# Pair 0 of an AdaLN/LoRA FFN kernel: the third copy, two sets of low parts, the last tile row of x and the adapters put elsewhere

**Trace summary.** One profiled execution on the slowest core, in us unless ns is written; L12 is line 12 of the kernel. 1 busy time (PEld: TensorE's weight loads), 2 busy tenths in 40 slices (PEclk: granted clock), 3 DMA queues, 4 the chain that ended last, 5 costly groups with the idle time before them and its releaser, 6 DMA issues.

```text
span 1623.9 us, 19843 instructions
## 1 busy us (share of the span) xinstructions
PE 1595.2 (98%) x7004; PEld 1300.8 (80%) x7004; DVE 1052.0 (65%) x1725; ACT 684.6 (42%) x1211; POOL 144.4 (9%) x241
## 2 busy tenths in 40 slices
PE   6899999999999999999998999999999999999999
PEld 5688888888888888877887888888888888888777
DVE  7876666666668986554547666666666787555432
ACT  6444344443445454443435344444434444444321
POOL 0010000000000132001100000000000000000011
PEclk9899999999999999999999999999999999999999
DMA  6243333333357655545543333333333754335342
GB/s 204 62 145 111 104 103 106 104 105 108 107 198 255 212 177 187 163 158 188 188 147 101 106 109 105 105 110 110 111 110 110 261 174 148 106 119 166 98 162 85
DMA packets 92613, 224.39 MB, mean 138 GB/s; under 512 B 12578, under 2 KB 14754, under 8 KB 92514
## 3 DMA queue, kind: packets, MB, share of 16 engines
q1 hardware_dynamic: 74994, 165.69, 32.5%
q0 software_dynamic: 17520, 57.42, 9.6%
HBM read 173.78 MB, written 49.28 MB: 137 GB/s over the span
## 4 chain that ended last, share of the span: by engine, by line
PE 97%; DVE 2%; SPq 0%; issue 0%; ACT 0%; DMA 0%; ACTq 0%; DVEq 0%
PE bank L1479 96%; DVE xr L974 0%; DVE w L974 0%; PE bank L1715 0%; SPq L403 0%; DMA raw<-in_a_gu 0%; DVE r_mv L1124 0%; ACT r_mv L644 0%; ACT w L644 0%; SPq L358 0%; DVE s_tmp L1010 0%; PE bank L1721 0%; DVE b_st L1054 0%; SPq L391 0%; ACT ev L644 0%
## 5 line engine op out<-in xcount | busy, mean ns | idle before, releaser
L1479 PE MATMUL bank<-xr,w 128*128 128x512 f32 x6232 | 1461.9, 391 | 25.1 <-DVE xr L974 13.5
L1479 PEld LDWEIGHTS bank<-xr,w 128*128 128x128 f32 x6232 | 1174.3, 189 | 277.5 <-ACT ev L644 12.4
L974 DVE TENSOR_TENSOR w<-raw,w 128x512 fp32r<-128x512 f32 (+1 forms) x266 | 180.5, 682 | 209.4 <-ACT w L644 209.1
L644 ACT ACTIVATE w<-raw 128x512 fp32r<-128x512 f32 (+1 forms) x266 | 164.3, 621 | 248.0 <-PE bank L1479 243.4
L974 DVE TENSOR_TENSOR w<-s_tmp,w 128x512 fp32r<-128x512 f32 x168 | 115.4, 688 | 183.3 <-ACT w L644 183.2
L644 ACT ACTIVATE ev<-bank 128x512 f32<-128x512 f32 x142 | 83.9, 597 | 251.8 <-PE bank L1479 251.5
L644 ACT ACTIVATE w<-s_tmp 128x512 fp32r<-128x512 f32 x168 | 104.9, 626 | 138.3 <-PE bank L1479 66.1
L974 DVE TENSOR_TENSOR xr<-x_tile,xr 128x512 fp32r<-128x512 f32 x216 | 151.9, 722 | 2.0 <-ACT xr L644 1.9
L644 ACT ACTIVATE xr<-x_tile 128x512 fp32r<-128x512 f32 x216 | 129.1, 617 | 4.2 <-DMA x_tile<-in_x_t 2.3
L974 DVE TENSOR_TENSOR w<-x_tile,w 128x512 fp32r<-128x512 f32 x100 | 75.1, 751 | 76.1 <-ACT w L644 75.1
L644 ACT ACTIVATE w<-x_tile 128x512 fp32r<-128x512 f32 x100 | 63.2, 632 | 143.0 <-PE bank L1479 143.0
(11 more groups left out here) (121 smaller groups left out, 895.4 us busy)
## 6 DMA issues: line engine op xcount, KB each, us to landing
raw<-in_w_stream SPq DMA_DIRECT2D x122, 512.0 KB, 3.9
x_tile<-op_d SPq DMA_DIRECT2D x140, 256.0 KB, 2.7
op_d<-t_tmp POOLq DMA_DIRECT2D x80, 256.0 KB, 3.0
op_d<-ev POOLq DMA_DIRECT2D x60, 256.0 KB, 2.3
x_tile<-in_w_stream SPq DMA_DIRECT2D x60, 256.0 KB, 4.3
raw<-in_w_stream SPq DMA_DIRECT2D x56, 256.0 KB, 3.5
b_raw<-in_b_gu SPq DMA_DIRECT2D x88, 128.0 KB, 2.6
x_tile<-in_x_t SPq DMA_DIRECT2D x32, 256.0 KB, 5.8
```

Of the source, the lines that this page charges most:

```text
L644: return ae.activation(dst, src, ACT.Copy)
L974: return ve.tensor_tensor(dst, src, high.bitcast(fp32), ALU.subtract)
L1479: return pe.matmul(ps, left, right, start=start, stop=stop, skip_group_check=True)
```

**Starting point.**

- median of three runs: 1623.95 us
- profiled execution, its own time: 1625.73 us
- its span: 1623.9 us
- TensorE busy: 1595.2 us (98%), 7004 matmuls
- VectorE busy: 1052.0 us (65%)
- ScalarE busy: 684.6 us (42%)
- mean granted clock of TensorE: 0.995 of full speed

**Task.**

```python
# layer 1: gated FFN, F = 2752, each batch with its own rank-16 adapter
gate = x @ W_gate.T + 0.5 * (x @ A_gate[i].T) @ B_gate[i].T
up   = x @ W_up.T   + 0.5 * (x @ A_up[i].T)   @ B_up[i].T
act  = silu(gate) * up
y    = act @ W_down.T + 0.5 * (act @ A_down[i].T) @ B_down[i].T
# layer 2: base product and 8 experts of rank 16, top 2 by a gate with softmax weights
out = x + y @ base_w.T + base_b + 2 * sum_e w_e * (y @ lora_A[e].T) @ lora_B[e].T
```

**Change tried.** Five edits. In super-block 0 the raw tiles of x's last tile row (kk = 3) are loaded into `t_tmp` (one tile for each of B11 to B22); the low parts of that row no longer overwrite them and are written ahead of `x_sums_first(3)`. ScalarE's `p_high(0, 1)`, which writes into tiles 2 and 3 of `t_tmp`, waits for the readers of these tiles. VectorE's low parts of T2 stand ahead of `p_low(0, 0)` and `p_low(0, 1)`. VectorE's `lo(op + 6)`, the low part of A22's weights, stands ahead of the low parts of T4. TensorE runs `adapters(0)` between `remainder(0)` and `remainder(1)`. In both super-blocks ScalarE's third copy stands ahead of `hi(op + 9)` and `hi(op + 10)`.

```diff
+        def plain_raw(s, b, kk):
+            return t_tmp[:, PLAIN.index(b)] if s == 0 and kk == HK - 1 else x_raw[b][kk]
...
-                sp.dma_start(x_raw[b][kk], x_t[c, k]).then_inc(x_full[kk][b], 16)
+                sp.dma_start(plain_raw(s, b, kk), x_t[c, k]).then_inc(x_full[kk][b], 16)
...
                 ae.wait_ge(slab_used, s * OPS + O_AGU + t + 1)
+                if s == 0 and t == 1:
+                    ae.wait_ge(t_calc[T4], HK)
+                    ae.wait_ge(x_ready[B22], HK)
                 rnd((phl2 if t else phl)[:, 0], ps_p[t][:]).then_inc(p_hi, 1)
...
                 ae.activation(X[0], X[0], ACT.Silu).then_inc(silu_done, 1)
-                hi(op + 9)
-                hi(op + 10)
                 ae.wait_ge(slab_used, op + turn(0, S3) + 1)
...
                 rnd(Z, ps_a[0][:]).then_inc(copied, 1)
+                hi(op + 9)
+                hi(op + 10)
                 hi(op + 11)
...
-                if s == 0:
+                if s == 0 and kk < HK - 1:
                     ve.wait_ge(t_calc[T4 if b == B21 else T3], kk + 1)
                     ve.wait_ge(t_calc[T2 if b == B22 else T1], kk + 1)
...
             lo(4)
+            x_plains(0, 3)
             x_sums_first(3)
-            x_plains(0, 3)
...
             calc_s4(0, 0)
+            for kk in range(HK):
+                x_sum(0, T2, kk)
             p_low(0, 0)
             p_low(0, 1)
-            for kk in range(HK):
-                x_sum(0, T2, kk)
...
                 r_low(s, 1)
+                lo(op + 6)
                 if s == 0:
                     for kk in range(HK):
                         x_sum(0, T4, kk)
-                lo(op + 6)
                 lo(op + 7)
...
                 remainder(0)
-                remainder(1)
                 if s > 0:
+                    remainder(1)
                     pe.wait_ge(out_evac, 2 * s * KT)
-                adapters(0)
-                adapters(1)
+                    adapters(0)
+                    adapters(1)
+                else:
+                    adapters(0)
+                    remainder(1)
+                    adapters(1)
```

More of the change, by code:

```diff
@@ L674, in x_plain @@
                 ae.wait_ge(x_full[kk][b], 16 * (s + 1))
-                rnd(xr[:, b, 0, kk], x_raw[b][kk]).then_inc(xp_hi[b], 1)
+                rnd(xr[:, b, 0, kk], plain_raw(s, b, kk)).then_inc(xp_hi[b], 1)
             def x_plains(s, kk):
@@ L1020, in x_plain @@
                 ve.wait_ge(xp_hi[b], HK * s + kk + 1)
-                if s == 0:
+                if s == 0 and kk < HK - 1:
                     ve.wait_ge(t_calc[T4 if b == B21 else T3], kk + 1)
                     ve.wait_ge(t_calc[T2 if b == B22 else T1], kk + 1)
-                low_part(xr[:, b, 1, kk], x_raw[b][kk], xr[:, b, 0, kk]).then_inc(x_ready[b], 1)
+                low_part(xr[:, b, 1, kk], plain_raw(s, b, kk), xr[:, b, 0, kk]).then_inc(x_ready[b], 1)
             def x_plains(s, kk):
@@ L1032, in x_sums_first @@
                     ve.wait_ge(x_full[kk][b], 16)
-                b11, b12, b21, b22 = (x_raw[b][kk] for b in PLAIN)
+                b11, b12, b21, b22 = (plain_raw(0, b, kk) for b in PLAIN)
                 ve.tensor_tensor(x_raw[T1][kk], b12, b11, ALU.subtract).then_inc(t_calc[T1], 1)
```

**Predicted.** TensorE, busy 98% of the span, was taken as the bound. 9.8 us in super-block 0 plus 5.6 in super-block 1, 15.4 off the profiled 1625.73, gave 1610.3, stated as 1610; 8-in-10 range 1607.8 to 1613.3.

**Effect.** New time over old: 0.9912, so faster.

The changed kernel takes 1610.37 us (median of six runs, 1610.0 to 1610.46); the kernel before, in six runs beside it, 1624.39 us (1623.27 to 1625.99). The ratio is 0.9912, 95% interval 0.9899 to 0.9925: 14.0 us less, more than the scatter of either kernel. The forecast was 1610.

A forecast was written before the change was run, and what follows sets the result against it.

The forecast's parts named there:

- The stuck copy: Pair 0, both super-blocks: ScalarE's third copy, its bank complete, is stuck in the queue while TensorE waits 7.32 and 4.23 us.
- Super-block 1: With the copy moved, A22 starts at 858.75 instead of 862.63 and pair 1 gains 5.6 us: 3.9 wait, 1.7 clock.
- The front: Super-block 0 before A22: VectorE's idle and TensorE's wait are filled, so `r_low(0, 0)` runs at 42.35 against 44.54: 2.2 us.
- ScalarE's new wait for T2's last tile: Front of super-block 0: that tile is summed at 30.05 instead of 27.6; some 2.4 us of wait, with 2.51 idle behind.
- A22 and what follows: Super-block 0: A22 starts at 52.8, pair 1 comes 10.9 us earlier, pair 2 9.8 earlier, carried to the end.
- The 1.1 us that pair 1 gives back: Super-block 0: TensorE reaches pair 1's third copy before it ends, so 10.9 us gained becomes 9.8 at pair 2.
- rival (d): Pair 2's up weights in super-block 0 come no earlier and TensorE stands until the old time: 1627 to 1629; chance 0.03.
- The clock: A22 runs at full clock once its long waits go: 2.6 us in super-block 0, 1.7 in super-block 1.
- rival (a): TensorE's remaining short waits, 0.65 to about 1.1 us, bring the clock down: 1612 to 1614; chance 0.16.
- the place of x's last tile row: Front of super-block 0: its low parts come four sums (2.5 us) earlier, from 25.7, ahead of `remainder(3)` at 27.9.
- the wait for `add_fifth`: Super-block 0, after A22 and before pair 1: TensorE waits for it, taking 0.8 us off the gain.
- one low stretch present or absent: Start of super-block 0, 20 us: faster runs before the change had no low stretch, so gain up to 1.5 us less there.

**Why the prediction was right, point by point.**

**The stuck copy.** Right in both super-blocks: the wait named the copy, and with the copy moved alone it is gone. The copy alone gives 12.1 us and without it the rest gives 1.3. Super-block 1 was reckoned at 5.6 and gave 5.7, both as a wait (0.46 left, 0.65 reckoned) and as clock (3.01 us for A22).

**The front.** The forecast for `r_high` was 40.75, measured 40.17; `r_low` 42.35, measured 41.88, so the chain came 2.7 us forward and not 2.2. ScalarE's new wait for T2's last tile is there, 2.43 us at 29.86, and ends just in time, `p_high` at 34.57 (34.85 reckoned). TensorE's front ended at 38.46 - 24 x 0.227 = 33.0 (32.5 reckoned).

**A22 and what follows.** Its start was reckoned at 52.8 (52.46), pair 1's at 57.7 (57.36), pair 1's third copy at its end at 76.4 (75.56 + 0.58 = 76.1), pair 2's at 79.7 (79.53). The 1.1 us that pair 1 gives back of pair 0's 10.9 are 1.3 of 11.3 in the trace. The DMA for pair 2's up weights landed as early as forecast, 1.03 us of wait for VectorE at 72.91, which is what rival (d) hung on.

**The clock.** The granted clock is 1.00 in every window of 10 us up to 1600, its mean is 1.000 in all six runs, and none of the short waits that rival (a) named (0.84, 0.42, 0.50 and 0.46 in the trace) brought it down. The granted clock doesn't show the slow start: up to 18 us it stands at 1.00 while TensorE runs 3 or 4 matmuls per us, against 6 later. The kernel before has the same 3 or 4 there.

**What was not right.** Four steps.

First, the prediction took the place of x's last tile row as a need of the front ("its low parts came at 28.25 and after the earlier trace rows and now come four sums (2.5 us) earlier") and gave it no price; undone by itself it changes nothing that shows (1610.41). TensorE then starts the adapters' product `t_lora(0)` 0.9 later (39.18 against 38.30). The prediction itself had TensorE done by 38.8 and ScalarE by 40.8, so it held 2.0 us of slack that such a delay had to get through first. Whether the edit has worth when the adapters aren't in the gap (1612.05 against 1611.02) is left open by the scatter.

Second, the wait for `add_fifth` is 0.42 us by its row, 0.6 counted from start to start as the prediction did, and not 0.8: a term sized too large.

Third, the difference between the execution profiled before and the median of three runs (1.8 us) was read as one low stretch present or absent. The traces with TensorE's old order and without the stretch (21.14 us for the 92 matmuls, twice) show that both occur. But the kernel before spans 5.3 us in 17 runs, more than one such stretch at 20 us can give. The mean granted clock orders these runs without exception: 1622.17 to 1623.14 us at 0.997, 1624.37 to 1625.15 at 0.996, 1625.34 to 1626.26 at 0.995 and 1627.44 at 0.994. A difference of 0.003 over 1624 us is 4.9 us, so nearly all of the scatter goes with the time at the low clock. The profiled execution has low stretches behind all three of its long waits; which of them is longer or shorter in the other runs is open. So the 15.4 us of the sum belong to an execution at 0.995 with all three (15.7 by its trace), and against the median of six runs beside it the gain was 14.0. The prediction had allowed for this (a smaller gain where a stretch was missing) and stayed by the sum from that execution, 1610.3, rather than 1608.55 from the median; that choice was right.

Fourth, the page "TensorE: Matmul & The Clock Gate" of the Trainium skill (Part 1) was used to say that 1608.5 to 1612 were all open, as the number of slow matmuls at the start differs between executions. The first matmuls do differ in pace between these traces (the first 12 took 5.06 us in the kernel before, 5.36, 4.84 and 4.46 in three experiments), but the changed kernel's six runs lie within 0.46 us. Its trace offers a reason: at `r_high` TensorE was 0.9 us ahead of ScalarE, so that a slower start can hide. No run shows that by itself, and other kernels with the same order of TensorE's front spread more: 1.7 us with the copy put back, 1.6 with T2 behind (all five at 1.000), 2.4 with the low part of A22's weights behind.

**What to carry to other kernels.**

When an engine with a low busy share is named as the releaser of a long wait, read its own timeline at that place: here a copy whose input had been ready for 4 to 7 us stood in the queue behind two roundings whose inputs were not. Put what the bound engine waits for ahead of what isn't ready, and count the clock into the price of a wait: 1.6 to 2.5 us beside the 4.2 and 7.3. Edits that may hide each other's gain (two at the front here) must be undone singly and together before one of them is kept for its own sake; the shorter change with x's last tile row in its old place measures the same. Before a difference of a microsecond between medians is explained, sort the single runs by their mean granted clock: here that separated a price that comes with every run from one that comes only where the clock falls.

**What the runs showed of the hardware.**

Whether the granted clock fell at a wait of TensorE was not a matter of the wait's length alone. Behind waits of 1.81 us, 2.65 and 2.68 us the granted clock fell to 0.50, 1.2 GHz, for part of what followed; behind 1.47, 1.53 and 2.38 it stayed at 2.4 GHz; at the four of 4.23 to 7.62 us it fell each time. Here 1.81 us brought the fall and 2.38 us did not, so for waits of this size both must be reckoned with, at 1.3 to 1.6 us of price (22.76 or 22.45 against 21.14 us for 92 matmuls, 4.57 against 3.0 for a product). Nor did the fall come at a fixed place. Two windows of the kernel before show it:

```profile
19.50:20.00 0.50, 0.50 (x3) 0.58 1.05 409
...
57.00:57.50 0.50, 0.00 (x0) 0.63 0.00 0
```

At the wait of 7.32 us, which began at 54.5, the granted clock went down at 57.1, within the wait; at the wait of 1.81 us it went down at 19.6, 1.0 us after the matmuls had begun again at 18.60.

A tensor_tensor of GpSimd on SBUF held a tensor_tensor of VectorE up for more than half of GpSimd's own duration: 0.69 us became 1.64 to 1.78 beside GpSimd's 1.4 to 1.8. The three single VectorE instructions held up ended 0.55 us after GpSimd's did (9.92 after 9.37, 19.70 after 19.14, 23.80 after 23.25). The Trainium skill has this ("SBUF — State Buffer", section "SBUF: two separate sides"): the two engines share a pair of ports as an exclusive lock held for the whole instruction, also between a GpSimd instruction that reads SBUF and a VectorE instruction with two inputs there. By that rule, the trace agrees: one VectorE instruction is long for each of GpSimd's four, and the ones next to it are not.
